# A four-layer network on one core: latent attention in 64-blocks with four heads at once, and P times V in odd steps

**Profiler page.** One profiled execution on the slowest core, in us unless ns is written; L12 is line 12 of the kernel. 1 busy time (PEld: TensorE's weight loads), 2 busy tenths in 40 slices (PEclk: granted clock), 3 DMA queues, 4 the chain that ended last, 5 costly groups with the idle time before them and its releaser, 6 DMA issues. The chain is left out here.

```text
span 2548.9 us, 64487 instructions
## 1 busy us (share of the span) xinstructions
PE 2066.7 (81%) x26073; PEld 1323.8 (52%) x26073; DVE 1477.1 (58%) x3601; ACT 1135.2 (45%) x1838; POOL 717.8 (28%) x743
## 2 busy tenths in 40 slices
PE   4486899977789997774788886478887579999997
PEld 1132577753257775234555585246653225777774
DVE  5544788725478773544666533567762455666663
ACT  4542566643256664332455532336663421333333
POOL 0302667620266762012221024222200121212210
PEclk8787999998799999886899987679998756999998
DMA  3000000000000000004344212044420012333320
GB/s 127 0 0 0 2 3 3 3 2 0 0 2 3 3 3 2 0 4 135 104 100 107 71 42 86 18 106 95 99 51 0 37 62 84 110 111 115 102 88 34
DMA packets 92661, 122.16 MB, mean 48 GB/s; under 512 B 9344, under 2 KB 78464, under 8 KB 89024
## 3 DMA queue, kind: packets, MB, share of 16 engines
q1 hardware_dynamic: 90328, 113.92, 15.7%
q0 software_dynamic: 2048, 4.20, 0.6%
HBM read 67.75 MB, written 49.15 MB: 46 GB/s over the span
## 5 line engine op out<-in xcount | busy, mean ns | idle before, releaser
L1304 ACT ACTIVATE at_pr<-ps 128x768 f32<-128x768 f32 x256 | 201.1, 811 | 125.8 <-PE ps L1205 98.1
L1606 ACT ACTIVATE at_pr<-ps 128x768 f32<-128x768 f32 x128 | 103.7, 810 | 232.8 <-PE ps L1542 232.8
L697 POOL TENSOR_TENSOR la_tc<-la_ta,la_tb 128x512 f32<-128x512 f32 x128 | 162.7, 1271 | 113.1 <-DVE la_tb L993 109.0
L714 PE MATMUL ps<-w_l0f,la_hs 128*128 128x512 f32 x256 | 153.9, 685 | 46.1 <-DVE la_tb L993 39.6
L1348 DVE TENSOR_REDUCE at_m<-ps 128x2 f32<-128x256 f32 x256 | 108.4, 424 | 130.1 <-PE ps L1205 113.2
L1349 DVE TENSOR_REDUCE at_m<-ps 128x2 f32<-128x512 f32 x256 | 174.4, 681 | 0.0
L1901 POOL TENSOR_TENSOR at_parts<-at_ta,at_tb 128x512 f32<-128x512 f32 x64 | 81.3, 1270 | 293.0 <-DVE at_tb L1891 293.0
L1205 PE MATMUL ps<-cast 64*64 64x256 bf16 x2048 | 149.2, 280 | 0.0
L684 POOL TENSOR_TENSOR la_qn<-la_tc,la_rn 128x512 f32<-128x512 f32 x128 | 134.0, 1047 | 52.9 <-issue 36.9
L991 DVE TENSOR_TENSOR la_ta<-ps,la_tab 128x512 f32<-128x512 f32 x128 | 88.1, 689 | 96.6 <-ACT la_sq L917 96.6
L1222 PE MATMUL ps<-at_ks,at_qs 54*64 54x128 bf16 (+3 forms) x2048 | 92.6, 257 | 61.3 <-ACT at_pr L1304 32.4
(11 more groups left out here) (343 smaller groups left out, 5025.9 us busy)
## 6 DMA issues: line engine op xcount, KB each, us to landing
scratch_latent<-at_parts SPq DMA_DIRECT2D x32, 640.0 KB
at_qs<-scratch_latent SPq DMA_DIRECT2D x32, 320.0 KB
at_ks<-scratch_latent SPq DMA_DIRECT2D x32, 320.0 KB
scratch_alibi<-at_parts SPq DMA_DIRECT2D x32, 192.0 KB
at_ks<-scratch_alibi SPq DMA_DIRECT2D x32, 192.0 KB
scratch_rope<-at_parts SPq DMA_DIRECT2D x32, 192.0 KB
at_ks<-scratch_rope SPq DMA_DIRECT2D x32, 192.0 KB
w_l0f<-in_l0f SPq DMA_DIRECT2D x2, 1689.5 KB, 15.9
```

What stands on the lines that cost most here:

```text
L697: nc.gpsimd.tensor_tensor(tc[:, x, :], ta[:, x % 2, :], tb[:, x % 2, :], ALU.add).then_inc(s.la_tc, 1)
L714: nc.tensor.matmul(ps[:, 0, :], hs[:, i % QSLOTS, t * P:(t + 1) * P], w("wq" if p < 2 else "wk"), start=True, stop=True).then_inc(s.la_pro ...
L1304: nc.scalar.activation(pr[:, p % RING, :, :], ps[:, at:at + 2, 0:384], ACT.Exp, scale=scale).then_inc(s.at_prob, 1)
L1606: nc.scalar.activation(pr[:, p % RING, :, :], ps[:, 6:8, 0:384], ACT.Exp, scale=scale).then_inc(s.at_prob, 1)
```

**Timings so far.**

- time, median of three: 2556.56 us (2553.86 to 2557.31)
- the profiled execution: its own time, its span: 2550.7 us, 2548.9 us
- busy share of the span: PE, DVE, ACT, POOL: 81%, 58%, 45%, 28%
- first to last exponential of latent attention: 2144.0 to 2520.2 us
- one row there, from a P times V at 2300.24 us to the one eight steps on at 2325.11 us: 24.87 us
- granted TensorE clock, 2300 to 2400 us (latent): 1.00
- granted TensorE clock, 1640 to 2010 us (layer 2's attention and its surroundings): 0.89

**Task.**

```python
# layer 3: 16 heads; q and k have 8 content and 32 rotary elements, v has 8
kv_c = rms_norm(x @ W_kv) * g_kv                       # rank 32
q_c  = x @ W_q                                         # rank 64
q = concat([heads(q_c @ W_qdec, 8), rope(heads(q_c @ W_qrope, 32))])
k = concat([heads(kv_c @ W_kdec, 8), rope(heads(x @ W_krope, 32))])
v = heads(kv_c @ W_vdec, 8)
scores = where(causal, einsum('bhqd,bhkd->bhqk', q, k) / sqrt(40), -inf)   # 256 x 256 a head
out = einsum('bhqk,bhkd->bhqd', softmax(scores), v)
return merge_heads(out) @ W_o
```

**Patch.** In latent attention, queries and keys are cut into blocks of 64. A step now takes four heads (`c` and `e`) through two of the four query blocks, each matmul in one quarter of TensorE's array: 64 of its rows and 64 of its columns. The causal masks of the scores are added by TensorE, as those of the transposed scores were, and VectorE finds the maxima by two plain reductions over both banks instead of four masked ones. The values lie block-diagonally for pairs of heads, 32 columns wide, and P times V is done in steps 0, 1, 4 and 5 for all heads of a half. The exponential covers 640 columns instead of 768, the maxima need four transposes instead of two, and the last three projections of a row come one step later. In layers 1 and 2, P times V moves from the even steps to the odd ones, and the transposed scores, the small transposes, the output and the stores to scratch come later by a step or, for the stores, by a row.

```diff
-KEY_LAG, VALUE_LAG, VALUE_ROW, RING = 4, 6, 2, 4
+KEY_LAG, VALUE_ROW, RING = 4, 2, 4
...
+BLOCK_V = [(8 * e + 2 * g + c) * D8 + d for c in range(2) for e in range(2) for g in range(4) for d in range(D8)]
+BLOCK_O = [(8 * e + 4 * half + 2 * g + c) * D8 + d for half in range(2) for e in range(2) for g in range(2) for c in range(2)
+           for d in range(D8)]
...
+        KEY_LAG, VALUE_LAG = 5, 7
...
-                if live(i, 0):
-                    a.wait_parts(sp, i)
-                    if live(i, slots):
-                        at_least(sp, s.at_stacked, 16 * (sd0 + nst * (i - slots + 1)))
-                    at_least(sp, s.at_scratch, 64 * (row0 + i))
-                    for dst, src in a.scratch_stores(i):
+                if live(i, 1):
+                    r = i - 1
+                    a.wait_parts(sp, r)
+                    if r >= slots:
+                        at_least(sp, s.at_stacked, 16 * (sd0 + nst * (r - slots + 1)))
+                    at_least(sp, s.at_scratch, 64 * (row0 + r))
+                    for dst, src in a.scratch_stores(r):
                         sp.dma_start(dst, src).then_inc(s.at_scratch, 16)
...
-                    if live(i, BACK) and x == 0:
-                        turn_back(i)
+                    if x % 2 == 1:
+                        row = KEYED + (x < VALUE_LAG)
+                        if live(i, row):
+                            values(i - row, (i - row) % slots, (x - VALUE_LAG) % HP)
+                            values(i - row, (i - row) % slots, (x + 1 - VALUE_LAG) % HP)
                     if live(i, KEYED) and x == 0:
                         shifts(i, n)
-                    if live(i, BACK) and x == 2:
-                        output(i)
+                    if live(i, BACK) and x == 1:
+                        turn_back(i)
                     if live(i, VALUE_ROW) and x == 2:
                         value_rows(i, (n - VALUE_ROW) % slots)
+                    if live(i, BACK) and x == 3:
+                        output(i)
                     for r in product_at.get(x, ()) if live(i, 0) else ():
                         product(i, n, r)
-                    if live(i, VALUE) and x == 6:
+                    if live(i, VALUE) and x == 7:
                         turn(i)
-                    if x % 2 == 0:
-                        row = KEYED + (x < VALUE_LAG)
-                        if live(i, row):
-                            values(i - row, (n - row) % slots, (x - VALUE_LAG) % HP)
-                            values(i - row, (n - row) % slots, (x + 1 - VALUE_LAG) % HP)
...
-        V = sb("v", [P, slots, 2, 8, 64])
-        m2 = sb("m2", [P, slots, 2, P])
-        mh = sb("mh", [H16, L], a.dtype)
-        pr = sb("pr", [P, RING, 2, 384])
+        V = sb("v", [P, slots, 4, HP, 32])
+        m2 = sb("m2", [P, slots, 4, HP])
+        mh = sb("mh", [HP, 2 * L], a.dtype)
+        pr = sb("pr", [P, HP, 2, 320])
...
-        junk = sb("junk", [P, 2, 2, 3 * P])
...
+        SCORED = (((3, 0), (0, 256)), ((1, 0), (2, 128)))
+        VALUES = {0: (0, (0, 1)), 1: (0, (2, 3)), 4: (1, (0, 1)), 5: (1, (2, 3))}
+        KEYED = (((0, 0), (3, 256)), ((1, 0), (2, 192)))
...
-                for q in range(2):
-                    m = nc.tensor.transpose(ps[:, 0, q * P:(q + 1) * P], m2[:, n, q, :], k.cf("identf"))
+                for j in range(4):
+                    out = ps[0:HP, 0, :].rearrange("p (c j t) -> p j c t", c=2, j=4)[:, j]
+                    m = nc.tensor.transpose(out, m2[:, n, j, :], k.cf("identf"))
                 m.then_inc(s.at_shift, 1)
...
-                for q in range(2):
-                    m = nc.tensor.matmul(ps[:, 0, q * P:(q + 1) * P], xv[:, n, q * P:(q + 1) * P], value_w,
-                                         start=True, stop=True)
+                for j in range(4):
+                    for c in range(2):
+                        m = nc.tensor.matmul(ps[64 * c:64 * c + 64, 0, 64 * j:64 * j + 64], xv[:, n, 64 * j:64 * j + 64],
+                                             value_w[:, 64 * c:64 * c + 64], start=True, stop=True)
                 m.then_inc(s.at_vprod, 1)
...
-            def stacks(n, x, e, rows):
-                r, c = slice(64 * e, 64 * e + rows), slice(x * L, (x + 1) * L)
+            def stacks(n, h, e, rows):
+                r, c = slice(64 * e, 64 * e + rows), slice(h * L, (h + 1) * L)
                 return a.Qs[r, n, c], a.Ks[r, n, c]
+
+            def masks(bank, name, first, apart):
+                for c in range(2):
+                    for e in range(2):
+                        r = slice(64 * e, 64 * e + 64)
+                        out = ps[64 * c:64 * c + 64, bank + e, first:first + 2 * apart].rearrange("p (b t) -> p b t", b=2)[:, :, 0:64]
+                        rows = k.cb(name, 64 * e, 64)[r, :].unsqueeze(1).to_broadcast([64, 2, 64])
+                        m = nc.tensor.matmul(out, k.cb("ident", 64 * e, 64)[r, :], rows, start=False, stop=True,
+                                             skip_group_check=True)
+                return m
 
             def scores(i, n, x):
                 u = HP * (row0 + i) + x
                 if x == 0:
                     pe.wait_ge(s.at_stacked, 16 * (sd0 + nst * (i + 1)))
                 at_least(pe, s.at_max, u)
-                for block_q, cols, keys in ((0, 0, P), (P, P, 2 * P)):
-                    for e in range(2):
-                        q, kk = stacks(n, x, e, stack_rows)
-                        o = ps[:, 2 + e, :]
-                        m = nc.tensor.matmul(o[:, cols:cols + keys], q[:, block_q:block_q + P], kk[:, 0:keys],
-                                             start=True, stop=True)
-                m.then_inc(s.at_score, 1)
+                for j, col in SCORED[x % 2]:
+                    for c in range(2):
+                        for e in range(2):
+                            q, kk = stacks(n, x // 2 * 2 + c, e, stack_rows)
+                            nc.tensor.matmul(ps[64 * c:64 * c + 64, 2 + e, col:col + 64 * (j + 1)],
+                                             q[:, 64 * j:64 * j + 64], kk[:, 0:64 * (j + 1)],
+                                             start=(col == 0), stop=False, skip_group_check=True)
+                first, apart = ((192, 64), (64, 192))[x % 2]
+                masks(2, "causal_q", first, apart).then_inc(s.at_score, 1)
 
             def keyed(i, n, x):
                 u = HP * (row0 + i) + x
                 if x == 0:
                     pe.wait_ge(s.at_mrow, 16 * (md0 + nm * (i + 1)))
                 at_least(pe, s.at_prob, u)
-                for keys, cols, first in ((0, 0, 0), (P, 2 * P, P)):
-                    for e in range(2):
-                        q, kk = stacks(n, x, e, last)
-                        nc.tensor.matmul(ps[:, 6 + e, cols:cols + L - first], kk[:, keys:keys + P], q[:, first:L],
-                                         start=(cols == 0), stop=False, skip_group_check=True)
-
-            def keyed_masks():
-                for e in range(2):
-                    for cols in (0, 2 * P):
-                        m = nc.tensor.matmul(ps[:, 6 + e, cols:cols + P], k.cb("ident"), k.cb("causal_k"), start=False,
-                                             stop=(cols > 0), skip_group_check=True)
-                m.then_inc(s.at_keyed, 1)
-
-            def values(i, n, x):
-                u = HP * (row0 + i) + x
-                pe.wait_ge(s.at_prob, u + 1)
-                if x == 0:
+                for j, col in KEYED[x % 2]:
+                    for c in range(2):
+                        for e in range(2):
+                            q, kk = stacks(n, x // 2 * 2 + c, e, last)
+                            nc.tensor.matmul(ps[64 * c:64 * c + 64, 6 + e, col:col + L - 64 * j],
+                                             kk[:, 64 * j:64 * j + 64], q[:, 64 * j:L],
+                                             start=(col == 0), stop=False, skip_group_check=True)
+                masks(6, "causal_k", 0, KEYED[x % 2][1][1]).then_inc(s.at_keyed, 1)
+
+            def values(i, n, half, blocks):
+                pe.wait_ge(s.at_prob, HP * (row0 + i) + 4 * half + 4)
+                if half == 0 and blocks[0] == 0:
                     at_least(pe, s.at_raw, row0 + i)
                     pe.wait_ge(s.at_vread, row0 + i + 1)
-                half, slot = x // 4, x // 2 % 2
-                for q, cols, first in ((0, 0, 0), (1, 2 * P, P)):
+                for j in blocks:
+                    unit = 0 if j in (0, 3) else 1
+                    col = dict(KEYED[unit])[j]
                     for e in range(2):
-                        j = 2 * e + x % 2
-                        o = ps[32 * j:32 * j + 32, 1, half * L + first:(half + 1) * L]
-                        m = nc.tensor.matmul(o, V[:, n, q, 4 * half + j, 24 * slot:24 * slot + 32], pr[:, x % RING, e, cols:cols + L - first],
```

(28 more changed lines are left out.)

**Effect.** The kernel now needs 2.3% less time.

The changed kernel takes 2498.12 us (median of four, 2489.84 to 2502.75) against 2555.97 us before: a ratio of 0.977, 95% interval 0.9755 to 0.9784, or 58 us less. The profiled execution after took 2501.46 us with a span of 2499.7 us, 49 us under the one before.

A forecast was written before the change was run, and what follows sets the result against it. The prediction took TensorE to bound latent attention: 3.3 us saved per row, 52 us in all, less 9 us for VectorE waits and nothing for layers 1 and 2, from 2555.97 us to 2513 us, range 2480 to 2545.

The forecast's parts named there:

- TensorE sets the pace there: Latent attention: TensorE busy 99.6 of 100 us, VectorE 64.7; shortening TensorE's work shortens the kernel, once per row, sixteen times.
- The step falls from 1.75 to 1.22 us: Latent attention: scores and transposed scores about 0.55 us each, masks about 0.12, which saves 4.2 us per row.
- P times V saves 0.50 us per row: Latent attention: P times V falls from 768 to 640 columns per half, by about 0.5 us per row.
- A change of array shape costs about 0.14 us: Latent attention: one more such change in each step gives back 1.1 us per row.
- 9 us off for VectorE's products and maxima: Latent attention, steps with a projection: VectorE nears TensorE's pace, and single pairs of banks make that a wait, 9 us.
- the 3.3 forecast: Latent attention: us saved per row after giving back 1.1 for array shape changes and 0.3 for two more transposes.
- 52 us from the rows less those 9: Latent attention: 3.3 us saved per row, 52 us in all, less 9 us for waits for VectorE.
- the way to a slower kernel: Latent attention: TensorE's clock falls to 0.87, each row waits 1 us more, about 2576 us; chance of slower 0.11.
- Layers 1 and 2 count for nothing: Attentions of layers 1 and 2: the change only reorders work around waits; nothing counted, some 10 us either way.

**Why the prediction was right, and what it missed.**

The forecast was a gain of 43 us, all in latent attention, to 2513 us in a range from 2480 to 2545. The gain is 58 us, to 2498 us: the direction and the range held, and the estimate was 15 us too cautious. The main cause of the measured gain is TensorE's shorter row in latent attention: 24.87 us before and 21.97 after, sixteen times. With the new latent attention alone the kernel took 2514 us, 44 us less than before (33 to 54). That this lies so near the 43 forecast is partly luck, as losses to the clock were not in the sum, and the interval is wide.

- **TensorE sets the pace there: right.** Giving VectorE plain maxima and TensorE the masks, in the old blocks, took VectorE from 64.7 to 49.3 busy us of 100 and made the kernel 51 us slower. Putting four more quarter matmuls of 128 columns into each step of the changed kernel raised a row from 21.97 to 23.51 us and the kernel by 29 us between the medians.

- **The step falls from 1.75 to 1.22 us, plus 0.14 for a change of array shape: right in the sum.** It measured 1.37 us, with the parts off by up to 0.06. Four float32 matmuls in quarters do run side by side, as layer 0's rows had shown: 320 columns instead of 384 take 0.60 and 0.54 us instead of 0.76 and 0.75. These columns fall away because blocks of 64 waste less along the causal diagonal than blocks of 128. They are not all of it: at 0.75 us for 384 columns, 320 would take about 0.63. The rest is that a column took less time in quarters (0.54 us for 320) than in tiles of 64 by 128 (0.75 us for 384), and why stays open. P times V saves 0.50 us per row, as forecast.

- **A change of array shape costs about 0.14 us: of the right size.** Where masks on the whole array were put between tiles of 64 by 128, a step grew by 0.53 us, of which the masks' own columns were to be 0.24. That leaves 0.29 us for going to the whole array and back, or about 0.14 for one change, an estimate from these two numbers. The Trainium skill, "TensorEngine Tiling (Array Packing)", section "Tiling Modes", says that going to another tiling mode drains the engine while going to another tile of the same mode does not. The trace agrees as far as the cost goes: masks in the same quarters as the scores cost 0.06 us.

- **9 us off for VectorE's products and maxima: such a wait came, but in another place, and about half as large.** TensorE's waits for VectorE's maximum, which the forecast had in mind, were small in the changed kernel: weight loads waited 3.0 us in all and matmuls 1.5 between 2160 and 2460 us. What came instead is a wait of TensorE's transposes for VectorE's division of the attention output, 0.36 us in a steady row and 4.5 us over twelve rows of that stretch; the steady rows of the kernel before have none. The division stands behind the products of the row's last projection, which the change puts one step later, and the step in which it could hide is shorter. With this wait added back, the gain of 2.90 us in a row is 3.26, an estimate, which is the 3.3 forecast.

- **52 us from the rows less those 9: near the measured gain, but losses to the clock and to idle time were left out of the sum.** Sixteen rows at 2.90 us make 46 us, and the stage shrank by 34 in the profiled execution. Of the 12 us between them about 6 went to the clock (4.4 us in one row, and 3.3 less 1.3 of idle time in another, as told below). These are windows of the changed kernel (length, then busy time of PE, PEld, DVE, ACT and POOL, clock, DMA share, GB/s):

```profile
2136.00:2140.00 4.00, 4.00 (x48) 2.64 (x41) 1.68 (x4) 0.70 (x1) 1.27 (x1) 0.50 0.00 0
2140.00:2144.00 4.00, 4.00 (x44) 2.55 (x40) 1.70 (x5) 0.70 (x1) 1.26 (x1) 0.52 0.01 4
2144.00:2148.00 4.00, 4.00 (x100) 2.76 (x100) 3.04 (x7) 1.00 (x2) 1.61 (x2) 1.00 0.07 24
...
2384.00:2386.00 2.00, 1.75 (x22) 1.27 (x26) 0.27 (x1) 0.70 (x1) 0.00 (x0) 1.00 0.05 12
2386.00:2388.00 2.00, 2.00 (x37) 1.57 (x30) 1.88 (x5) 0.23 (x1) 0.83 (x1) 0.56 0.00 0
2388.00:2390.00 2.00, 2.00 (x8) 1.49 (x7) 0.22 (x1) 0.48 (x1) 0.44 (x1) 0.59 0.00 0
```

  The granted clock was 0.50, 1.2 GHz, until 2144 us, with TensorE busy without a gap from 2120 us on. The first row's exponentials began at 2129.3, so most of that row ran at half clock and took 26.4 us, where the kernel before had its clock back soon after its first row began and took 24.1. Between 2386 and 2390 us the clock fell again, after TensorE had stood idle for 1.3 us until 2384.25, and that row took 25.2 us. These two rows are 4.4 and 3.3 us over the steady row, the idle time included. Two other rows took 1.8 us more together at a clock of 1.00, with TensorE idle for 0.6 to 0.7 us in each, and the last four rows saved 9.6 us instead of 11.6. What TensorE stood idle for in those three rows stays open.

  The late clock at the start also came without the new latent attention. With only layers 1 and 2 reordered, and latent attention as before, that stage began at 2126.3 us, the clock was 0.50 until 2140 us, and the first row took 30.1 us:

```profile
2136.00:2140.00 4.00, 4.00 (x22) 2.57 (x22) 1.51 (x9) 0.81 (x1) 0.02 (x1) 0.50 0.02 4
2140.00:2144.00 4.00, 3.59 (x46) 2.81 (x40) 2.24 (x11) 0.81 (x1) 1.60 (x2) 0.94 0.16 57
```

  That short matmuls with waits between them take TensorE's full clock away was named as the way to a slower kernel. It did not come to that: from 2144 to 2386 us the changed kernel's clock was 1.00, with one or two short waits in each row.

- **Layers 1 and 2 count for nothing, with some 10 us either way: this step failed.** Their reordering alone, with latent attention as before, gave 19 us (11 to 26). The forecast took them only to reorder work around waits, and left out SyncE's queue. With SyncE's stores of q and k to scratch memory one row later and nothing else, the kernel before became 12 us faster (8 to 16). At the start of layer 1 the first load of the stacks had waited behind the stores of two rows, eight issues over 15.3 us. For 6.2 us of these SyncE waited until GpSimd had finished the second row's data. With four issues ahead of it, over 5.4 us, it left 8.9 us sooner and the first scores came 9.0 us sooner. The rest of the reordering shortened layer 2: from its first to its last score matmul it took 225.7 us with the reordering, and 229.6 us before. Which of the moved pieces does that stays open.

**What to carry to other kernels.**

Where TensorE is busy all the time, count the columns that it streams in each tile, and the changes of array shape, from start to start in the timeline: this gave a new step of 1.36 us where 1.37 was measured, though its parts were off by up to 0.06. Work moved from another engine to the one that sets the pace cost more than its own columns here where it changed the array shape, 0.53 us a step, and 0.06 us where it kept it. A shorter step also gives less time to hide another engine's work in, as VectorE's division shows. And read every hunk for what it does to the order of a DMA queue: at the start of layer 1 a load stood behind the stores of another row, whose data was not ready, and this held up the first scores by 9 us.

**What the runs showed of the hardware.**

With TensorE busy without a gap from 2120 to 2144 us in the changed kernel, its granted clock stayed at 0.50 for all of that time. An added group of bfloat16 masks of 128 by 128 cost 0.53 us a step between float32 matmuls on 40 rows, and groups of 64 by 64 only 0.06 us behind those in quarters. SyncE took its queue in order at the start of layer 1: the loads of a row stood behind the stores of the next row while SyncE waited 6.2 us for that row's data. Four of these stores took 5.4 us to issue in the first row and 2.0 us in the second.
